# A three-layer interaction tower: transposes and row stores moved within odd steps, first pattern rows loaded in 16 blocks, ScalarE and GpSimd orders swapped

## The diff under test

Three things are edited. First, in odd steps 3 to 27 the transposes move from ahead of layer 2's first slot to ahead of its last one (index 5), ScalarE's copy to `x0t` moves to the end of its step, and SyncE issues the row stores after the step's tile loads. Second, at the start the partner rows of step 0 are loaded in 16 blocks of 8 rows, six of them from SyncE's queue behind one tile load and ten from ScalarE's, where there were 7 larger blocks; the partner rows of step 1 go into `x_sb[2]`, which is not in use yet. Third, ScalarE makes `s_sb` of layer 2 directly after `x_sb` of layer 2, ahead of layer 1 of the next step, and GpSimd makes the layer 2 products of step s ahead of the layer 1 products of step s + 1.

```diff
-TR_SLOT = {1: 5, 2: 0}
-TURN = {0: 1, 2: 2, **{s: (s + 3) // 2 for s in range(3, STEPS - 4, 2)}}
+EARLY_TURN = {0: (1, 5), 2: (2, 0)}
+LATE_TURN = {s: ((s + 3) // 2, 5) for s in range(3, STEPS - 4, 2)}
...
+SINGLE_BLOCKS = tuple((g, i, i + 1, int(i >= g)) for g in range(P // QUAD) for i in range(QUAD // FB))
+FIRST_ON_SP = 6
...
+        partner_sb = [x_sb[2] if s == 1 else partner for s in range(STEPS)]
...
             store_rows(0)
-            load_partner(0)
-            for g in range(len(GROUPS)):
-                load_a(0, g)
+            sp.wait_ge(rows_stored[0], 16 * ROWS_DMAS)
+            load_a(0, 0)
+            for g, lo, hi, shift in SINGLE_BLOCKS[0:FIRST_ON_SP]:
+                sp.dma_start(partner[QUAD * g + FB * lo:QUAD * g + FB * hi, :, :].rearrange("p c n -> p (c n)"),
+                             partner_rows(0, lo, hi, shift)).then_inc(partner_in, 16)
+            load_a(0, 1)
...
-                if s in TURN:
-                    store_rows(2 * TURN[s])
-                    store_rows(2 * TURN[s] + 1)
+                if s in EARLY_TURN:
+                    for half in range(2):
+                        store_rows(2 * EARLY_TURN[s][0] + half)
...
                         load_a(s + 2, g)
+                if s in LATE_TURN:
+                    for half in range(2):
+                        store_rows(2 * LATE_TURN[s][0] + half)
...
-            for s in range(STEPS):
+            products(1, 1)
+            products(2, 0)
+            gather_half(5)
+            for s in range(1, STEPS):
+                products(2, s)
                 if s + 1 < STEPS:
                     products(1, s + 1)
-                products(2, s)
                 gather_half(s + 5)
...
-                    if turn is not None and k == TR_SLOT[layer]:
-                        transpose(turn, after)
+                    if k == turn[1]:
+                        transpose(turn[0], after)
...
                 if s < STEPS:
                     keep_x(2, s)
+                    keep_s(2, s)
                 if s + 1 < STEPS:
                     keep_x(1, s + 1)
-                    keep_s(1, s + 1)
-                if s in TURN:
-                    take_x0t(TURN[s])
+                if s in EARLY_TURN:
+                    take_x0t(EARLY_TURN[s][0])
                 if s + 1 < STEPS:
                     show_x(1, s + 1, (2, s - 1))
+                    keep_s(1, s + 1)
                 if s < STEPS:
-                    keep_s(2, s)
                     keep_relu01(1, s)
                 if s + 1 < STEPS:
                     show_s(1, s + 1, (2, s - 1))
+                if s in LATE_TURN:
+                    take_x0t(LATE_TURN[s][0])
```

More of the change, by code:

```diff
@@ L36 @@
 X_SLOTS = 4
-TR_SLOT = {1: 5, 2: 0}
-TURN = {0: 1, 2: 2, **{s: (s + 3) // 2 for s in range(3, STEPS - 4, 2)}}
+EARLY_TURN = {0: (1, 5), 2: (2, 0)}
+LATE_TURN = {s: ((s + 3) // 2, 5) for s in range(3, STEPS - 4, 2)}
 IDS = 4
-FIRST_ON_ACT = 4
 F1, F2 = 512, 256
@@ L61, in turned @@
 def turned(s):
-    return 1 + sum(at < s for at in TURN)
+    return 1 + sum(at < s for at in (*EARLY_TURN, *LATE_TURN))
 def row_field(r):
@@ L132, in cin @@
         partner_ps = [s_ps if s == 1 else tr for s in range(STEPS)]
+        partner_sb = [x_sb[2] if s == 1 else partner for s in range(STEPS)]
+        partner_total = [16 * (len(SINGLE_BLOCKS) + len(PARTNER_BLOCKS) * s) for s in range(STEPS)]
         mlp_banks = [bank[:, c, :] for bank in (tr, x_ps, s_ps) for c in range(2)]
@@ L195, in store_rows @@
                     at = s - DRAM_STEPS
-                    sp.wait_ge(partner_in, 16 * len(PARTNER_BLOCKS) * (at + 1))
+                    sp.wait_ge(partner_in, partner_total[at])
                     for g in range(len(GROUPS)):
@@ L226, in load_partner @@
                 sp.wait_ge(rows_stored[s % 2], 16 * ROWS_DMAS * (s // 2 + 1))
[L227 to L230, removed]
+                sp.wait_ge(partner_shown, 1 if s == 2 else s)
+                sp.wait_ge(squared, 1 if s == 2 else s)
+                for g, lo, hi, shift in PARTNER_BLOCKS:
                     sp.dma_start(partner[QUAD * g + FB * lo:QUAD * g + FB * hi, :, :]
@@ L457, in take_bank, with layer_of @@
                 return acc[n % 2]
-            def layer_of(layer, s, turn=None, after=None):
+            def layer_of(layer, s, turn=(None, None), after=None):
                 bank = take_bank(layer, s)
@@ L495, in _ @@
                 if s < STEPS:
-                    layer_of(1, s, TURN[0] if s == 0 else None, 0)
+                    layer_of(1, s, EARLY_TURN[0] if s == 0 else (None, None), 0)
                 if 1 <= s < STEPS - 1:
@@ L499, in _ @@
                 if s >= 1:
-                    layer_of(2, s - 1, TURN.get(s), s + 1)
+                    layer_of(2, s - 1, {**EARLY_TURN, **LATE_TURN}.get(s, (None, None)), s + 1)
             pe.wait_ge(mlp_in, 16 * 3)
@@ L545, in show_partner @@
             def show_partner(s):
-                act.wait_ge(partner_in, 16 * len(PARTNER_BLOCKS) * (s + 1))
+                act.wait_ge(partner_in, partner_total[s])
                 if s != 1:
@@ L551, in show_partner @@
                     act.wait_ge(slot_full, slots_end(0, 0 if s == 2 else s - 1))
-                nc.scalar.activation(partner_ps[s][:, :, :], partner[:, :, :], ACT.Copy).then_inc(partner_shown, 1)
+                nc.scalar.activation(partner_ps[s][:, :, :], partner_sb[s][:, :, :], ACT.Copy).then_inc(partner_shown, 1)
             def square(s):
-                act.wait_ge(partner_in, 16 * len(PARTNER_BLOCKS) * (s + 1))
+                act.wait_ge(partner_in, partner_total[s])
                 if s >= 1:
                     act.wait_ge(slot_used, FIRST_SLOT[0, s - 1] + 1)
-                nc.scalar.activation(squares[:, :, :], partner[0:M, :, :], ACT.Square).then_inc(squared, 1)
+                nc.scalar.activation(squares[:, :, :], partner_sb[s][0:M, :, :], ACT.Square).then_inc(squared, 1)
             def keep_x(layer, s):
@@ L565, in keep_x @@
                     act.wait_ge(pool_used[1], s + 1)
+                if layer == 2 and s == 0:
+                    act.wait_ge(partner_shown, 2)
+                    act.wait_ge(squared, 2)
                 if s > 0:
@@ L631, in _ @@
             act.wait_ge(rows_stored[0], 16 * ROWS_DMAS)
-            for g, lo, hi, shift in PARTNER_BLOCKS[0:FIRST_ON_ACT]:
+            for g, lo, hi, shift in SINGLE_BLOCKS[FIRST_ON_SP:]:
                 act.dma_start(partner[QUAD * g + FB * lo:QUAD * g + FB * hi, :, :].rearrange("p c n -> p (c n)"),
@@ L637, in _ @@
             act.wait_ge(rows_stored[1], 16 * ROWS_DMAS)
-            act.wait_ge(partner_shown, 1)
-            act.wait_ge(squared, 1)
             for g, lo, hi, shift in PARTNER_BLOCKS:
-                act.dma_start(partner[QUAD * g + FB * lo:QUAD * g + FB * hi, :, :].rearrange("p c n -> p (c n)"),
+                act.dma_start(x_sb[2][QUAD * g + FB * lo:QUAD * g + FB * hi, :, :].rearrange("p c n -> p (c n)"),
                               partner_rows(1, lo, hi, shift)).then_inc(partner_in, 16)
```

## The program it belongs to

```python
e = jnp.stack([tbl_0[ids[:, 0]], ..., tbl_31[ids[:, 31]]], axis=1)   # (2048, 32, 16)
xk, outs = e, []
for W in (W0, W1, W2):          # (32, 32, 64), (32, 64, 64), (32, 64, 64)
    xk = relu(einsum('bmd,bhd,mhk->bkd', e, xk, W))
    outs.append(sum(xk, axis=2))
z = concatenate(outs, axis=1)   # (2048, 192)
h = concatenate([z, dense_ctx], axis=1)
h = relu(h @ W_top1 + b_top1)
h = relu(h @ W_top2 + b_top2)
y = h @ W_top3
```

## Baseline

| what | value |
|---|---|
| median of three runs | 1428.89 us |
| time of the profiled execution | 1424.78 us |
| its span, first to last instruction | 1422.8 us |
| TensorE matmul busy | 1164.0 us (82%) |
| VectorE busy | 1110.4 us (78%) |
| GpSimd busy | 917.1 us (64%) |
| ScalarE busy | 842.6 us (59%) |
| granted TensorE clock, mean | 0.947 |
| chain that ended last | VectorE 27%, TensorE 24%, issue 22%, DMA 16% |

### Profiler output for the unedited kernel

How to read it: one execution, slowest core, us unless ns; L and a number is a source line. 1 busy time by engine, 2 the same in 40 slices (tenths; PEclk the granted TensorE clock), 3 DMA queues, 4 the chain that set the end, 5 groups by cost and what they waited for, 6 DMA issues and landing times.

```text
span 1422.8 us, 13872 instructions
## 1 busy us (share of the span) xinstructions
PE 1164.0 (82%) x5008; PEld 368.9 (26%) x5008; DVE 1110.4 (78%) x505; ACT 842.6 (59%) x877; POOL 917.1 (64%) x582
## 2 busy tenths in 40 slices
PE   0038979879889797979889797979799797999998
PEld 0002223222222222222222222322222222222233
DVE  0037969888969796989969796979979796999820
ACT  0026766565757675665757675665757675777432
POOL 7728886786777777686777767676876767233300
PEclk9969989989989998999999898999989998999999
DMA  2454343425353433425353433424353433433100
GB/s 45 112 194 108 141 112 110 169 107 171 137 169 139 151 142 81 153 96 168 137 170 139 155 140 87 165 86 158 138 169 138 158 140 105 168 138 108 48 6 0
DMA packets 86156, 179.77 MB, mean 126 GB/s; under 512 B 17892, under 2 KB 64740, under 8 KB 69688
## 3 DMA queue, kind: packets, MB, share of 16 engines
q1 hardware_dynamic: 69449, 173.82, 34.1%
q0 software_dynamic: 16384, 4.23, 3.0%
q10 hardware_dynamic: 255, 0.85, 0.2%
HBM read 159.43 MB, written 19.41 MB: 126 GB/s over the span
## 4 chain that ended last, share of the span: by engine, by line
DVE 27%; PE 24%; issue 22%; DMA 16%; SPq 4%; POOL 3%; ACT 3%; ACTq 0%; DVEq 0%; POOLq 0%
DVE slot L384 25%; PE acc L444 18%; DMA rep_b<-rows_dram 13%; POOL emb L324 3%; SPq L203 3%; DMA partner<-rows_dram 3%; PE tr L437 2%; ACT s_sb L585 1%; DVE z L401 1%; PE s_ps L523 1%; DVE z L394 1%; SPq L221 1%; SPq L206 1%; POOL pool_prod L345 1%; ACT x0t L542 1%
## 5 line engine op out<-in xcount | busy, mean ns | idle before, releaser
L444 PE MATMUL acc<-slot,w_sb 128*64 128x512 f32 x3840 | 872.4, 600 | 54.9 <-DVE slot L384 54.6
L324 POOL DMA_INDIRECT emb<-in_tbl,ids_sb x512 | 484.6, 946 | 152.7 <-issue 147.1
L444 PEld LDWEIGHTS acc<-slot,w_sb 128*64 128x64 f32 x3840 | 261.9, 137 | 657.7 <-issue 435.1
L345 POOL TENSOR_TENSOR pool_prod<-s_sb,rep_b 128x4096 f32<-128x4096 f32 x32 | 286.3, 8946 | 88.5 <-ACT s_sb L585 88.5
L384 DVE TENSOR_TENSOR slot<-s_ps,rep_a 128x2048 f32<-128x2048 f32 x98 | 221.0, 2284 | 151.9 <-PE acc L444 125.0
L384 DVE TENSOR_TENSOR slot<-x_ps,rep_b 128x2048 f32<-128x2048 f32 x128 | 287.0, 2283 | 18.8 <-issue 13.4
L384 DVE TENSOR_TENSOR slot<-x_ps,rep_a 128x2048 f32<-128x2048 f32 x128 | 286.8, 2283 | 6.4 <-ACT x_ps L594 6.4
L585 ACT ACTIVATE s_sb<-x_sb 32x1024 f32<-32x1024 f32 x256 | 270.1, 1055 | 4.0
L345 POOL TENSOR_TENSOR pool_prod<-s_sb,rep_a 128x2048 f32<-128x2048 f32 x32 | 145.7, 4552 | 185.1 <-issue 92.6
L573 ACT ACTIVATE x_sb<-acc 64x512 f32<-64x512 f32 x256 | 151.4, 591 | 99.8 <-PE acc L444 97.5
L444 PE MATMUL acc<-pool_prod,w_sb 128*64 128x512 f32 x768 | 191.2, 636 | 6.7 <-POOL pool_prod L345 6.7
(11 more groups left out here) (41 smaller groups left out, 238.5 us busy)
## 6 DMA issues: line engine op xcount, KB each, us to landing
rep_a<-rows_dram SPq DMA_DIRECT2D x64, 1024.0 KB, 8.6
rep_b<-rows_dram SPq DMA_DIRECT2D x64, 1024.0 KB, 6.6
rows_dram<-x0t SPq DMA_DIRECT2D x128, 128.0 KB
emb<-in_tbl,ids_sb POOLq DMA_INDIRECT x512
partner<-rows_dram SPq DMA_DIRECT2D x61, 96.0 KB
partner<-rows_dram SPq DMA_DIRECT2D x61, 64.0 KB
partner<-rows_dram SPq DMA_DIRECT2D x30, 128.0 KB
partner<-rows_dram SPq DMA_DIRECT2D x61, 32.0 KB
```

The costliest lines, as they stand in the source:

```text
L324: nc.gpsimd.indirect_dma_start(emb[i % 2][:, m, :], None, tables[m][:, :], bass.IndirectOffsetOnAxis(ap=ids_sb[:, i % IDS, m:m + 1], axis= ...
L345: nc.gpsimd.tensor_tensor(pool_prod[layer][:, :, :, :], s_sb[layer][:, :, :].unsqueeze(2).broadcast_to([P, 2, n, CH]), rep_tiles(s, t, n), ...
L444: last = nc.tensor.matmul(bank[H * c:H * c + H, :], weight, moving[:, c, :], start=start, stop=stop)
```

## Expected

VectorE and TensorE were taken to bound the kernel together. Odd-step gains summed to 101 to 120 us; 106 us off 1428.9 gave 1323 us, between 1300 and 1350, with 0.94 for faster.

## Timing with the edit

New time over old: 0.9074, so faster.

The changed kernel takes a median of 1296.24 us (1295.27 to 1297.5, four runs) against 1428.36 us before, a ratio of 0.9074 with a 95% interval of 0.9059 to 0.909: 132 us less. The two profiled executions span 1295.4 and 1422.8 us, 127.4 us apart; the one before was 3.6 us under its median.

The account below looks back on a forecast made before the run.

Parts of the forecast that it names:

- The cause: Head of layer 2, thirteen odd steps: transposes wait for a late gather, VectorE idles behind; five slots ahead end the wait.
- The term that was mis-sized: Odd steps: 7.8 us gained per step, from 100.9 us of TensorE waiting over 13 steps.
- the upper end: Odd steps: up to 9.2 us gained each, 128.5 us over 14 waits, if VectorE alone sets the pace.
- the 36 us: Odd steps without a VectorE reduction: transposes (1.90 us) remain, so TensorE bounds the step at about 36 us.
- a support: SyncE's list: tile loads no longer stand behind ten row stores; supports the main change, no size of its own.
- The feared way to a slower kernel: Stores last in SyncE's list make partner rows late; VectorE waits about 10 us per odd step, near 1440 us; slower 0.04.
- a second support: ScalarE and GpSimd orders: GpSimd gets layer 2 state earlier and finishes gathering earlier; no size of its own.
- The start: First 70 us, VectorE doing nothing: the 16 blocks may shift it a few us either way; left out of the sum.

## Review

### Why the prediction was right in its cause and short in its size

**The cause held.** The prediction said that in each of thirteen odd steps the transposes waited at the head of layer 2 for a gather that came late, that VectorE stood behind them, and that five slots of work ahead of them would cover the wait. That is what happened: VectorE's 128.5 us of waiting for TensorE between 200 and 1300 us are gone, and that is nearly all of the 132 us gained. The main cause of the measured gain is the move of the transposes behind five slots of layer 2, with ScalarE's copy and SyncE's row stores behind them. With those moves and the new start, but ScalarE's and GpSimd's orders as they were, the kernel took 1288.5 us; with the transposes alone put back at the head it took 1367.5 us, some 58 us under the kernel before on the same chip. So the other edits shorten the stall where it is left in place, and the move ends it without the new orders: the two shares overlap and cannot be added.

**The term that was mis-sized.** The prediction took 7.8 us for an odd step, TensorE's own wait, up to 9.2 at most, because "an odd step becomes bound by TensorE at about 36 us where VectorE has no reduction to do". That step was wrong. Such an odd step lasts 32.97 us, VectorE's own time, and with each set of transposes made three times over it still does, at 1294.7 us for the kernel. The saving of an odd step was 9.2 us with a reduction and 10.9 us without; over thirteen steps VectorE's waits of 128.5 us come to 9.9 each. I divided them by 14 waits for the upper end, though the trace puts two of the 14 (1.51 and 3.54 us) in one step. Nor did all thirteen steps stall alike: in the first, step 3, TensorE waited 0.58 us for the gather, and in the other twelve 7.4 to 9.4. A sum by VectorE's waits, 128.5 us, would have given 1300 us.

**Where the 36 us came from.** The even step's 34.07 us of TensorE and the transposes' 1.90 us make 35.97, and the odd step's own 35.11 us is not far below. Neither is what TensorE needs. The first is busy time in a step that VectorE paces: in the changed kernel a stretch of 32.97 us shows TensorE busy for 32.84 us with the eight transposes in it, and with each set made three times over again for 32.84. The second, 35.11 us in the odd step of before, was measured behind its own stall. The granted clock of that stretch is 0.92, and over the 9.55 us that follow the 7.40 us stall it is 0.79, a mean of time at 1.2 and time at 2.4 GHz. The eight transposes took 1.90 us there, and 1.09 in the changed kernel; the 16 matmuls on `pool_prod` took 4.67 and now 3.60. So part of the work that I counted as TensorE's was a cost of the stall, and it went with the stall: TensorE's busy time fell from 1164.0 to 1140.9 us for the same 5008 matmuls. The two groups together took 1.88 us longer behind the stall, enough to cover the 1.66 us by which VectorE's wait of 9.06 us exceeded TensorE's of 7.40. The Trainium skill says in "TensorE: Matmul & The Clock Gate", section "HAM oscillation — how this bites in real kernels", that a wait for a transfer can drop TensorE's clock, so that the work behind each wait starts slow. The rows of this stall agree, with 0.79 granted behind a wait of 7.40 us.

**Stores and tile loads.** The prediction called the loads that "no longer stand behind ten row stores" a support. They are more than that: with the stores ahead of the loads and the transposes late, the kernel took 1479.8 us, as `rep_b` then waited for the transposes, the copy and ten stores and VectorE for `rep_b`, 12.2 to 14.6 us in a step. The feared way to a slower kernel, partner rows that come late for being stored last, did not occur: no wait of VectorE from 200 to 1180 us is ended by them.

**The two orders.** The prediction took the swap on ScalarE and GpSimd for a second support, by which GpSimd finishes gathering earlier. It does: in an odd step with a reduction the last gather ends 10.1 us ahead of the transposes, and 6.0 with the old orders. The 4.1 us between them are about what the wait lost with the transposes at the head, where TensorE waits 3.23 us in such a step and had waited 7.40. Behind five slots this buys no time: with the old orders TensorE waits for the gather in six steps, 1.2 to 1.5 us each, and VectorE never does. What the swap adds is a 7.26 us wait of TensorE for layer 1's products early on, and without it the kernel was faster (ratio 0.9042 against 0.9074).

**The start.** The prediction left it out of the sum. VectorE's first product came at 66.07 us in place of 69.79, its second pair at 96.17 in place of 99.06: about 3 us gained. That part was read from the two traces alone and not run by itself. The lead did not last: when VectorE's one long wait in step 2 ends, the changed kernel stands at 217.70 us and the kernel before at 213.88 (with the old orders it is 208.44). The whole gain therefore comes in the steps after it.

### What to carry to other kernels

When one engine stalls on an input, size the gain by the idle time of the engine that will set the pace afterwards, not by the stalled engine's own wait, and do not take the stalled engine's busy time behind its stall as what it needs: its clock may have fallen there. When work with a late input is moved later in one engine's list, look at every queue that holds what follows from it, and move it behind whatever does not depend on it, or the wait only changes place. A reordering whose purpose another edit already serves can still cost where its first use is early.

### What had not been expected of the hardware

Tripling the transposes raised TensorE's busy time from 1140.9 to 1155.7 us and left the time unchanged, although TensorE already showed busy for 32.84 us of a 32.97 us step with its eight transposes, and showed the same 32.84 with 24: busy time that near to the span was not yet a limit. The Trainium skill says in "Perfetto Trace Analysis", section "Identifying the Most-Contended Engine", that TensorE's matmul busy share is not a good measure of how close it is to its roofline. These two numbers agree.

The wait that ends with an indirect gather is labelled "issue", not DMA, in the odd steps of before: the last gather's record ends at 634.00 us and the transposes start at 635.45. The Trainium skill says in "Perfetto Trace Analysis", section "DMA Instruction — SWDGE (GPSIMD)", that such a record ends when the descriptors are made and not when the data has moved. The 1.45 us between the two rows agree with it. The distance is not fixed: with the old orders, where `rep_a` and `rep_b` were loading at the time, the transposes of six steps waited for the gather until 5.4 to 5.6 us after its last record had ended. What makes it longer there was not tested.

One wait of the kind that the stores caused is still in the changed kernel: in step 2, which keeps its stores ahead of its loads, VectorE idles 13.3 us once, at 204 to 218 us (13.4 in the kernel before). Moving those stores was not tried.
